# Last layer's keys and values from high and low parts, the two segments joined by a mask, and a norm's low halves moved ahead of a scaling

## The diff under test

The two masked float32 contexts and GpSimd's work on them go. Instead the block-1 weights get a high part (ScalarE, steps 6 and 7 of the second attention) and a low part (DVE), stored where k1's parts were. For each item and each half of the context features, TensorE makes three float32r passes for the text weights into one bank and three for the ip weights into a second bank, over all 128 tokens. ScalarE copies the text bank scaled by a mask column, and DVE (`kv_join`) adds the ip bank times the other mask column. Items 0, 1 and 2 use pA and pB; item 3 (`KV_ASIDE`) uses pS0 and pS1, which `key_transposes` also writes. On DVE `norm_lows(2)` moves ahead of `norm_scale(3)`, and the joins of items 2 and 3 come behind that scaling.

```diff
+KV_ASIDE = 3
+KV_SPLIT = 6
-    tiles += [("kv", b) for b in range(0 if projection == "q" else 1, B, 2)]
+    tiles += [("kv", b) for b in range(B) if b != KV_ASIDE]
...
+        kv_raw_w = [kv_w0, kv_w1[:, :]]
+        kv_hi, kv_lo = ([split["k1"][i][:, kc * 4 * C:(kc + 1) * 4 * C] for kc in range(KC)] for i in range(2))
...
-            def context_parts(kc):
-
-                if kc == 0:
-                    for k in range(SLOTS):
-                        pool.wait_ge(lo_done[k], len(range(k, len(CHUNKS), SLOTS)))
-                    pool.wait_ge(c_ready, 1)
-                for c, (s0, s1), (z0, z1) in ((c_text, SEGS[0], SEGS[1]), (c_ip, SEGS[1], SEGS[0])):
-                    pool.tensor_tensor(
...
-                    pool.memset(c[:, kc, :, z0:z1], 0.0).then_inc(cm_ready, 1)
...
             def key_halves(b):
 
-                if b % 2 == 0:
-                    pool.wait_ge(a_done, A_AT["kv", b] + 1)
+                if b != KV_ASIDE:
+                    pool.wait_ge(b_done, B_AT["kv", b] + 1)
                 else:
-                    pool.wait_ge(b_done, B_AT["kv", b] + 1)
+                    pool.wait_ge(aside_done, 1)
...
+            def kv_high(kc):
+                if kc == 0:
+                    act.wait_ge(wA_in, 16 * 3)
+                else:
+                    act.wait_ge(kv1_in, 16)
+                nc.scalar.activation(kv_hi[kc], kv_raw_w[kc], ACT.Copy).then_inc(kv_hi_done, 1)
+
             def kv_copy(b):
...
+                bank = pA if b != KV_ASIDE else pS0
+                nc.scalar.activation(kv_raw[b][:, 0:C], bank[:, 0:C], ACT.Copy, scale=seg_scaled[:, 0:1])
+                last = nc.scalar.activation(kv_raw[b][:, C:2 * C], bank[:, C:2 * C], ACT.Copy, scale=seg_mask[:, 0:1])
+                last.then_inc(a_done if b != KV_ASIDE else kv_text, 1)
...
             def keys_values(b, kc):
 
-                if b + kc == 0:
-                    pe.wait_ge(kv1_in, 16)
-                    pe.wait_ge(wA_in, 16 * 3)
-                    pe.wait_ge(cm_ready, 2 * KC)
-                bank, done, full, at = (pA, a_done, a_full, A_AT) if b % 2 == 0 else (pB, b_done, b_full, B_AT)
+                banks = (pA, pB) if b != KV_ASIDE else (pS0, pS1)
+                pe.wait_ge(kv_lo_done, kc + 1)
                 if kc == 0:
-                    pe.wait_ge(done, at["kv", b])
-                for sg, c in enumerate((c_text, c_ip)):
-                    last = mm(bank[:, 0:2 * C], c[:, kc, b, :], kv_w[kc][:, sg, :], kc + sg == 0, kc + sg == KC)
-                if kc == KC - 1:
-                    last.then_inc(full, 1)
+                    if b != KV_ASIDE:
+                        pe.wait_ge(a_done, A_AT["kv", b])
+                        pe.wait_ge(b_done, B_AT["kv", b])
+                    else:
+                        pe.wait_ge(e_done, 2 * UNITS)
+                t = slice(b * N, (b + 1) * N)
+                for sg, bank in enumerate(banks):
+                    cols = slice(sg * 2 * C, (sg + 1) * 2 * C)
+                    for i, (c, w) in enumerate(((c_hi, kv_hi), (c_lo, kv_hi), (c_hi, kv_lo))):
+                        last = mm(bank[:, 0:2 * C], c[:, kc, t], w[kc][:, cols], kc + i == 0, kc == KC - 1 and i == 2)
+                    if kc == KC - 1:
+                        if b != KV_ASIDE:
+                            last.then_inc((a_full, b_full)[sg], 1)
+                        else:
+                            last.then_inc(aside_full, 1)
 
             def key_transposes(j):
 
                 if j < 2:
-                    pe.wait_ge(e_done, 2 * UNITS)
+                    pe.wait_ge(aside_done, 1)
...
+            def kv_low(kc):
+                dve.wait_ge(kv_hi_done, kc + 1)
+                nc.vector.tensor_tensor(kv_lo[kc], kv_raw_w[kc], kv_hi[kc].bitcast(F32), ALU.subtract).then_inc(kv_lo_done, 1)
+
+            def kv_join(b):
+
+                if b != KV_ASIDE:
+                    dve.wait_ge(a_done, A_AT["kv", b] + 1)
+                    dve.wait_ge(b_full, B_AT["kv", b] + 1)
+                else:
+                    dve.wait_ge(kv_text, 1)
+                    dve.wait_ge(aside_full, 2)
+                bank = pB if b != KV_ASIDE else pS1
+                for c0, factor in ((0, seg_scaled), (C, seg_mask)):
+                    last = nc.vector.scalar_tensor_tensor(out=kv_raw[b][:, c0:c0 + C], in0=bank[:, c0:c0 + C],
+                                                          scalar=factor[:, 1:2], in1=kv_raw[b][:, c0:c0 + C],
+                                                          op0=ALU.mult, op1=ALU.add)
+                last.then_inc(b_done if b != KV_ASIDE else aside_done, 1)
...
+                    if a == 1 and KV_SPLIT <= s < KV_SPLIT + KC:
+                        kv_low(s - KV_SPLIT)
+                    if a == 1 and s in KV_AT:
+                        kv_join(KV_AT[s])
                     if LAG_T <= s < PAIRS + LAG_T:
                         o_copy(a, s - LAG_T)
...
             norm_centre(3)
+            norm_lows(2)
             norm_scale(3)
-            norm_lows(2)
+            for b in range(len(KV_AT), B):
+                kv_join(b)
```

More of the change, by code:

```diff
@@ L168, in build @@
         ident = sb("ident", [P, P])
-        mask = sb("mask", [P, QH + 2 + Q1 * 32])
+        mask = sb("mask", [P, QH + 4 + Q1 * 32])
         spread = sb("spread", [P, OGROUPS, P])
@@ L173, in build @@
         zero = warm[:, 0:1]
-        head_mask, seg_mask, sum_cols = mask[:, 0:QH], mask[:, QH:QH + 2], mask[:, QH + 2:QH + 2 + Q1 * 32]
+        head_mask, seg_mask, seg_scaled, sum_cols = (mask[:, 0:QH], mask[:, QH:QH + 2], mask[:, QH + 2:QH + 4],
+                                                     mask[:, QH + 4:QH + 4 + Q1 * 32])
         xc = sb("xc", [P, B, C])
@@ L206, in build @@
         kv_w0 = strA[:, FT * C:FT * C + 4 * C]
-        kv_w = [t.rearrange("p (s n) -> p s n", s=2) for t in (kv_w0, kv_w1[:, :])]
+        kv_raw_w = [kv_w0, kv_w1[:, :]]
+        kv_hi, kv_lo = ([split["k1"][i][:, kc * 4 * C:(kc + 1) * 4 * C] for kc in range(KC)] for i in range(2))
         UNIT = Q1 * P
@@ L219, in build @@
                    for t in (qT, kT)]
-        c_text, c_ip = (staging[:, i * KC * T:(i + 1) * KC * T].rearrange("p (k b n) -> p k b n", k=KC, b=B) for i in range(2))
         kT1 = staging[:, 2 * KC * T:2 * KC * T + W1 * N]
@@ L264, in build @@
                              "nhi_done", "nlo_done", "n_ready"))
-        cT_full, chi_done, c_ready, cm_ready = (
-            sem(n) for n in ("cT_full", "chi_done", "c_ready", "cm_ready"))
+        cT_full, chi_done, c_ready, kv_hi_done, kv_lo_done, kv_text, aside_full, aside_done = (
+            sem(n) for n in ("cT_full", "chi_done", "c_ready", "kv_hi_done", "kv_lo_done", "kv_text", "aside_full", "aside_done"))
         a_full, b_full, a_done, b_done = (sem(n) for n in ("a_full", "b_full", "a_done", "b_done"))
@@ L392, in normalise @@
                                        ALU.mult).then_inc(norm_done, 1)
-            def context_parts(kc):
-                if kc == 0:
-                    for k in range(SLOTS):
-                        pool.wait_ge(lo_done[k], len(range(k, len(CHUNKS), SLOTS)))
-                    pool.wait_ge(c_ready, 1)
-                for c, (s0, s1), (z0, z1) in ((c_text, SEGS[0], SEGS[1]), (c_ip, SEGS[1], SEGS[0])):
-                    pool.tensor_tensor(
-                        c[:, kc, :, s0:s1],
-                        c_hi[:, kc, :].bitcast(F32).rearrange("p (b n) -> p b n", b=B)[:, :, s0:s1],
-                        c_lo[:, kc, :].bitcast(F32).rearrange("p (b n) -> p b n", b=B)[:, :, s0:s1], ALU.add)
-                    pool.memset(c[:, kc, :, z0:z1], 0.0).then_inc(cm_ready, 1)
             root(0)
@@ L419, in _ @@
                         residual(0)
-                    if a == 1 and 4 <= p < 4 + KC:
-                        context_parts(p - 4)
                     if (a, p) == (1, 7):
@@ L533, in exps @@
                     last.then_inc(e_done, 1)
+            def kv_high(kc):
[4 more added lines that the diff above has]
+                nc.scalar.activation(kv_hi[kc], kv_raw_w[kc], ACT.Copy).then_inc(kv_hi_done, 1)
             def kv_copy(b):
-                if b % 2 == 0:
+                act.wait_ge(const_in, 16 * 3)
+                if b != KV_ASIDE:
                     act.wait_ge(a_full, A_AT["kv", b] + 1)
                 else:
[L539 to L543, removed]
+                    act.wait_ge(aside_full, 1)
+                bank = pA if b != KV_ASIDE else pS0
+                nc.scalar.activation(kv_raw[b][:, 0:C], bank[:, 0:C], ACT.Copy, scale=seg_scaled[:, 0:1])
+                last = nc.scalar.activation(kv_raw[b][:, C:2 * C], bank[:, C:2 * C], ACT.Copy, scale=seg_mask[:, 0:1])
+                last.then_inc(a_done if b != KV_ASIDE else kv_text, 1)
             nc.scalar.dma_start(ident[:, :], ident_d).then_inc(ident_in, 16)
@@ L575, in _ @@
                         t_copies(a, s - LAG_T)
+                    if a == 1 and KV_SPLIT <= s < KV_SPLIT + KC:
```

(3 more changed lines are left out.)

## The computation

```python
# block 0, for x (32, 128, 160) and context (32, 128, 256); 20 heads of 64
n = layer_norm(x, ln1_g, ln1_b);  x = x + attention(n, n, a1_*)
n = layer_norm(x, ln2_g, ln2_b);  x = x + attention(n, context, a2_*)
x = geglu_ff(layer_norm(x, ln3_g, ln3_b), w1, b1, w2, b2) + x
# block 1; 20 heads of 8; the context is cut in two segments
text, ip = context[:, :77], context[:, 77:]
q = split(x @ Wq.T)
k, v = split(text @ Wk.T), split(text @ Wv.T)
k_ip, v_ip = split(ip @ Wk_ip.T), split(ip @ Wv_ip.T)
out = attend(q, k, v) + attend(q, k_ip, v_ip)
x = out @ Wo.T + bo + x
```

## The kernel as it stood

| | |
|---|---|
| time, median of 3 runs | 261.08 us (258.39 to 261.16) |
| profiled execution, its own time | 260.75 us |
| its span on the slowest core (4) | 259.0 us |
| spans of the 8 cores | 254.0 to 259.0 us |
| mean granted TensorE clock, cores 0 to 7 | 0.993, 0.993, 1.000, 0.987, 0.980, 0.987, 1.000, 0.987 |
| PE (TensorE) busy | 240.5 us, 93% |
| DVE (VectorE) busy | 151.0 us, 58% |
| ACT (ScalarE) busy | 142.3 us, 55% |
| POOL (GpSimd) busy | 128.4 us, 50% |
| chain that ended last | PE 78%, DVE 11%, ACT 5% |

### Profiler output for the unedited kernel

How to read it: one execution, slowest core, us unless ns; L and a number is a source line. 1 busy time by engine, 2 the same in 40 slices (tenths; PEclk the granted TensorE clock), 3 DMA queues, 4 the chain that set the end, 5 groups by cost and what they waited for, 6 DMA issues and landing times.

```text
span 259.0 us, 5552 instructions; the slowest of 8 cores (254.0 to 259.0 us)
## 1 busy us (share of the span) xinstructions
PE 240.5 (93%) x2002; PEld 195.2 (75%) x2002; DVE 151.0 (58%) x351; ACT 142.3 (55%) x484; POOL 128.4 (50%) x143
## 2 busy tenths in 40 slices
PE   4979989999999989988999999999979998899994
PEld 2847867888888868856888888887759886677773
DVE  3516587555648975525555555542563248899863
ACT  1356656466666632557655566552335447776760
POOL 2087735758667773108422552441633976773000
PEclk9968999999999999999999999999988999999999
DMA  4969997243230003000100000000000000000000
GB/s 90 215 120 246 239 287 244 61 131 97 74 92 0 3 0 94 23 1 0 42 0 3 0 3 0 1 3 0 18 1 0 3 0 0 3 3 15 4 15 25
DMA packets 11005, 13.95 MB, mean 54 GB/s; under 512 B 993, under 2 KB 7778, under 8 KB 10978
## 3 DMA queue, kind: packets, MB, share of 16 engines
q1 hardware_dynamic: 10832, 13.53, 19.8%
q10 hardware_dynamic: 146, 0.07, 0.1%
HBM read 13.27 MB, written 0.33 MB: 53 GB/s over the span
## 4 chain that ended last, share of the span: by engine, by line
PE 78%; DVE 11%; ACT 5%; issue 2%; POOL 2%; DMA 1%; DVEq 0%; POOLq 0%; ACTq 0%
PE pA L664 18%; PE pB L664 14%; PE pY L664 12%; PE pS L664 12%; PE pO L664 8%; PE pT_ L742 6%; ACT prob L530 3%; PE pS L816 2%; DVE nmx L1094 2%; PE pY L974 2%; PE pT_ L974 1%; DVE oT L1114 1%; DMA ident<-in_ident 1%; PE pS L810 1%; DVE prob L1046 1%
## 5 line engine op out<-in xcount | busy, mean ns | idle before, releaser
L530 ACT ACTIVATE prob<-pS,nmx 128x128 f32<-128x128 f32 x160 | 56.4, 379 | 26.8 <-DVE nmx L1094 26.8
L391 POOL TENSOR_TENSOR prob<-prob,rden 128x512 f32<-128x512 f32 x40 | 40.8, 1040 | 55.4 <-DVE rden L1103 55.2
L1094 DVE TENSOR_REDUCE nmx<-pS 128x4 f32<-128x512 f32 x40 | 25.7, 685 | 31.3 <-PE pS L664 31.3
L530 ACT ACTIVATION_READ_ACCUMULATOR prob<-pS,nmx 128x1 f32 x160 | 34.8, 217 | 0.0
L521 ACT ACTIVATE pT<-pT_ 128x512 f32<-128x512 f32 x29 | 17.6, 608 | 30.4 <-PE pT_ L742 30.2
L1088 DVE COPY kT<-pB 128x512 f32<-128x512 f32 x20 | 13.8, 689 | 21.9 <-PE pB L664 21.9
L742 PE MATMUL pT_<-ident,prob 128*128 128x128 f32 x160 | 24.5, 276 | 1.8 <-ACT pT L521 1.4
L664 PE MATMUL pS<-kT,qT 64*128 64x128 f32 x320 | 23.5, 286 | 1.6 <-ACT prob L530 1.3
L664 PEld LDWEIGHTS pS<-kT,qT 64*128 64x128 f32 x320 | 19.7, 189 | 6.2 <-issue 6.2
L742 PEld LDWEIGHTS pT_<-ident,prob 128*128 128x128 f32 x160 | 19.1, 141 | 6.2 <-issue 3.3
L664 PE MATMUL pO<-pT,V 128*64 128x128 f32 x320 | 21.9, 279 | 0.7 <-ACT pT L521 0.7
(11 more groups left out here) (247 smaller groups left out, 561.2 us busy)
## 6 DMA issues: line engine op xcount, KB each, us to landing
staging<-in_k SPq DMA_DIRECT2D x5, 320.0 KB, 7.5
staging<-in_v SPq DMA_DIRECT2D x4, 320.0 KB, 4.5
staging<-in_q SPq DMA_DIRECT2D x3, 320.0 KB, 3.9
strA<-in_wo SPq DMA_DIRECT2D x1, 800.0 KB, 10.2
strB<-in_wo SPq DMA_DIRECT2D x1, 800.0 KB, 7.2
staging<-in_q_rest SPq DMA_DIRECT2D x3, 240.0 KB, 4.7
row<-in_rows SPq DMA_DIRECT2D x1, 640.0 KB, 11.3
staging<-in_w SPq DMA_DIRECT2D x2, 320.0 KB, 2.9
```

The source lines that it names most:

```text
L391: pool.tensor_tensor(v, v, rden[:, u % 2, hh, :].unsqueeze(2).broadcast_to([P, B, N]), ALU.mult).then_inc(norm_done, 1)
L530: last = nc.scalar.activation(prob[:, u % 2, hh, b * N:(b + 1) * N], pS[hh][:, b * N:(b + 1) * N], ACT.Exp, bias=nmx[:, u % 2, hh, b:b + 1 ...
L1094: nc.vector.tensor_reduce(nmx[:, u % 2, hh, :], pS[hh][:, :].rearrange("p (b n) -> p b n", b=B), AX.X, ALU.max, negate=True).then_inc(m_do ...
```

## A guess before measuring

DVE's queue was taken to bound the hand-over from second attention to feed-forward. Residual add 0.6 us later, low halves 0.4 net gained, then transposes behind the last join: sum +2 to +2.8 us, 263.7 us, 8 in 10 between 260.8 and 266.3.

## Timing with the edit

The edit cost 5.0% of the run time.

The changed kernel takes 271.51 us, median of 4 runs (269.99 to 293.09), beside 260.96 us of the kernel before; the ratio is 1.050 with a 95% interval of 1.040 to 1.060. The ratios leave out executions in which one die ran over 1% longer than the other at a lower clock, like that of 293.09 us. One difference between the two occasions is known: in each of the four executions of the first, at least four of the eight cores had a mean granted clock under 0.95, and in the profiled one cores of both dies ran the last 60 us at 0.81.

A forecast was written before the change was run, and what follows sets the result against it.

The forecast's parts named there:

- The direction and the place: Third norm: keys' transposes wait for item 3's join, last in DVE's queue; value product at 195.0 to 195.8, not 192.99.
- The strongest rival: At the norm: other cores arrive earlier, joins fit DVE's wait, shorter products and early low halves win: 260 us; no separate chance.
- The step that failed: the first wait: Item 1's start waits for ScalarE's copies and two DVE joins: 181.7 instead of 180.08; residual add about 0.6 us later, 185.2.
- how far the half clock reaches: Behind the joins, transposes and the whole gate product take 0.9 us at full clock, 1.7 at half.
- what the order alone is worth: Third norm: low halves no longer wait for the scaling of 190.56, 1.0 us earlier, a gain of 0.4 net.
- the new products: Item products on TensorE: six passes take 0.8 us against 1.08 for four old records, saving 0.3 us in each half.

The follow-up runs named there:

- the repeated measurement: The changed kernel run again without edit on a later occasion, beside the kernel before: 266.95 us beside 260.80, ratio 1.023.
- the whole change with its two waits reduced: Changed kernel with the two last joins ahead of the second centring and item 1's first half behind the last weighing: 258.99 us, ratio 0.990.
- The kernel before with a similar wait: Kernel before plus four small DVE operations behind the third norm's first low halves, which TensorE awaits ahead of the keys' transposes: 263.69 us, ratio 1.009.
- early joins: Changed kernel with the two last joins moved on DVE from behind the second scaling to ahead of the second centring: 261.43 us, ratio 1.002.

## Review

### Why the prediction was wrong

**The main cause.** The change makes TensorE wait at two places for DVE's joins, the multiply and add that merge the second bank into the first: 2.1 us ahead of item 1's product, where it did not wait before, and 4.6 us ahead of the keys' transposes, where it waited 1.7. Its clock falls to 1.2 GHz behind the first wait on five of the eight cores and behind the second on all. With the joins of items 2 and 3 moved ahead of the second centring the kernel took 261.43 us instead of 266.95; with item 1's product also put behind the last weighing, 258.99, beside 260.80 of the kernel before. The other 4.6 us of the first measurement (271.51 against 266.95) go with a clock of 0.81 on some cores over the last 60 us, for which the forecast had no term either. The same kernel had none of it in its profile on another occasion.

**The direction and the place were right.** The kernel was to be slower because the first keys' transposes wait for the join of item 3, last in DVE's queue, and that is what the trace shows. The slowest core of the kernel before, on which the forecast was made (span 259.0 us), and the slowest of the repeated measurement (265.1) both begin the first half of item 0's product at 174.8 us, so their times can be set side by side:

| event, us | before | forecast | measured |
|---|---|---|---|
| item 1's product starts | 180.08 | 181.7 | 181.74 |
| residual add | 184.65 | 185.2 | 187.69 |
| keys' transposes start | | 194.1 | 196.62 |
| first value product | 192.99 | 195.0 to 195.8 | 198.59 |
| third gate product behind it | 198.65 | 2.0 to 2.8 later | 204.75 |

DVE's queue from the residual add to the transposes was forecast at 8.9 us and took 8.9. In the first measurement the slowest core was released at 194.43 us, near the 194.1 of the forecast, but that is luck: it ended the last transposes 2.5 us earlier than the core of the forecast did (177.57 against 180.08).

**The strongest rival did not come true.** It was that other cores are early, the joins fit into DVE's wait and the time is 260 us. The waits are 2.1 and 4.6 us on every core alike. With the joins put where DVE waits anyway the kernel took 261.43 us, and with item 1's product behind the weighing as well 258.99. So the rival named the repair and not the kernel at hand.

**The step that failed: the first wait.** The forecast had the residual add 0.6 us late, from a start 1.6 us later and cheaper products. It is 3.0 us late, and this is most of the miss. The start was right; what follows it wasn't. First, the clock fell behind this wait, which the forecast had no term for: from the end of the last transposes to the residual add it takes 8.0 us on the five cores with half clock and 6.5 on a core without, 1.5 us. Second, item 1's two halves were booked at 0.8 us each and took 1.12 and 1.08 at full clock, 0.6 us more: three passes in a row take 0.44 us (0.147 each, not 0.135), but those that begin after the wait or after the weighing 0.64 to 0.68. Third, the sum itself: from 181.7 the forecast's own durations (0.8, 1.0, 0.8, 1.1 and 0.1 us) lead to 185.5 and not 185.2.

**Mis-sized: how far the half clock reaches.** The forecast charged up to 0.8 us of half clock to the transposes and the first gate product, and nothing to what stands behind them. The two took 1.97 us and not 0.9 to 1.7, and the half clock lasted beyond the value product: up to the third gate product it cost another 0.5 us. On a core whose clock had stayed up in the kernel before, that last stretch cost 1.8 us (4.45 and 6.22 us). The slowest core pays less because it had half clock there already: 0.53 over 192.0 to 195.6 us, behind a wait of 1.7 us.

**Missed: what the order alone is worth.** The low halves ahead of the scaling were booked as 1.0 us of queue. Alone, in the kernel before, they bring 2.7 us (258.30 beside 261.04), because the wait falls from 1.7 to 0.5 us and the clock then stays at 1.00 behind it on all cores. In the changed kernel the late joins take this away again.

**What of the new products?** The order alone gives a ratio of 0.991 (0.986 to 0.996), and the whole change with its two waits reduced 0.990 (0.985 to 0.994). The high and low parts, the masks and the joins together bring nothing that this measurement can see; they were not measured without the small waits of 0.2 to 0.7 us that are left. GpSimd's masked contexts had cost nothing either: GpSimd sat idle 2.7 us before its next normalisation.

**Left open.** What made some cores run at 0.81 in the first measurement wasn't settled. The kernel before with a similar wait did not show it, nor did the profiled executions of the other experiments. That the change has a part in it isn't excluded: one execution of the repeat (283.44 us) and one of the kernel with both waits reduced (276.02) had cores with mean clocks of 0.87 to 0.89, and none of 27 executions of the kernel before had one below 0.98.

### What to carry to other kernels

When a product gets a second bank or a second reader, follow each bank's release through the other engine's queue: the instruction's place in that queue, not its length, is the price. Four joins of 0.3 us cost 5.5 us behind a scaling and nearly nothing ahead of the second centring, where DVE was blocked anyway. A short wait of TensorE costs its length, and more where the clock falls behind it: 1.5 us behind the wait of 2.1 us. So shortening a wait of 1.7 us by 1.2 brought 2.7.

Compare cores that came to the change alike. Which core is slowest can be settled long before it, as the next section shows.

### What the hardware showed

**A clock of 0.81 that holds.** Cores 0 and 1 of one die and 6 and 7 of the other ran 210 to 260 us of the changed kernel at 0.81, while cores 2 and 3, and 4 and 5, ran at 1.00, in the same execution. The windows of cores 1 and 2:

```profile
core 1: us, PE busy (x), PEclk, DMA share, GB/s
...
210.00:260.00 50.00, 49.16 (x474) 0.81 0.02 5
...
core 2: us, PE busy (x), PEclk, DMA share, GB/s
...
210.00:260.00 50.00, 45.98 (x544) 1.00 0.02 7
```

The spans are 270.7 and 261.0 us. The Trainium skill, "TensorE: Matmul & The Clock Gate", section "Seeing it yourself", describes a peak-current limiter that takes a whole die to 13/16 of the clock, "a third state beside the table's two". The 0.81 agrees with 13/16 = 0.8125; that the whole die goes down does not agree with this trace, where one pair of cores of each die stayed at 1.00.

**Half clock near the start picks the slowest core.** In both kernels some cores run part of 14 to 22 us at half clock and others don't, far ahead of the change. In the kernel before, core 4, then core 2 (stretch, length, PE busy, clock, DMA share, GB/s):

```profile
16.00:24.00 8.00, 7.31 (x33) 0.65 0.94 220
...
16.00:24.00 8.00, 7.92 (x56) 1.00 0.93 246
```

Core 4 begins the second attention's last transposes 3.6 us behind core 2 (179.64 and 176.06 us) and is the slowest of the eight. In six of the eight profiled executions shown here the slowest core is one that had half clock there for nearly 7 us. So a difference of 2 us between two kernels is read rightly only from cores with the same start.

**DVE waits for GpSimd, but not in every instruction.** While GpSimd's residual add ran (186.94 to 188.48 us on core 0, early joins), DVE's four joins, with one input from PSUM, ran at their usual 0.3 us. The second centring, a pair of instructions with two SBUF inputs each, added 1.67 us to the chain of waits in the changed kernel and 1.92 in the kernel before, where it began under that same GpSimd operation; the first centring, the same pair, added 0.33. The Trainium skill, "SBUF — State Buffer", section "SBUF: two separate sides", says that a DVE operation with two SBUF inputs and a GpSimd operation that reads SBUF hold a shared pair of ports one after the other; the two placements of the joins agree.
